# Two attention and feed-forward layers: four PSUM banks for gate and up, x transposed by DMA in the attentions, a halved last tile

**Trace summary.** One profiled execution on the slowest core, in us unless ns is written; L12 is line 12 of the kernel. 1 busy time (PEld: TensorE's weight loads), 2 busy tenths in 40 slices (PEclk: granted clock), 3 DMA queues, 4 the chain that ended last, 5 costly groups with the idle time before them and its releaser, 6 DMA issues.

```text
span 905.0 us, 10964 instructions
## 1 busy us (share of the span) xinstructions
PE 862.5 (95%) x3984; PEld 409.3 (45%) x3984; DVE 581.1 (64%) x854; ACT 489.5 (54%) x614; POOL 380.3 (42%) x219
## 2 busy tenths in 40 slices
PE   7999999879999989999999999979899999999996
PEld 4556444334444434444455544424344444444442
DVE  1477968989989978998847767767721411321155
ACT  4778788657886778578624445777620322023110
POOL 0554546656576756485660103757520221022000
PEclk9999999999999999999999999989999999999998
DMA  9950812314132132411500000322110111000111
GB/s 346 416 243 1 318 31 57 69 36 104 43 88 56 64 91 67 114 33 38 129 1 1 1 1 15 65 56 56 33 32 1 24 24 47 0 1 1 47 49 45
DMA packets 83717, 64.29 MB, mean 71 GB/s; under 512 B 75216, under 2 KB 75984, under 8 KB 80848
## 3 DMA queue, kind: packets, MB, share of 16 engines
q1 hardware_dynamic: 83088, 62.56, 23.5%
q10 hardware_dynamic: 576, 1.05, 0.4%
HBM read 41.31 MB, written 4.19 MB: 50 GB/s over the span
## 4 chain that ended last, share of the span: by engine, by line
PE 62%; DVE 17%; issue 5%; ACT 5%; DVEq 5%; POOL 4%; DMA 1%; SPq 1%; ACTq 0%; POOLq 0%
PE bank L1027 13%; PE bank L1020 13%; PE bank L1110 13%; DVE big L1310 6%; PE bank L1084 5%; PE bank L903 5%; DVEq L1311 4%; PE bank L936 3%; DVE sring L1298 3%; PE bank L915 3%; PE bank L978 3%; PE bank L955 3%; POOL attn L568 2%; PE bank L947 1%; ACT x_nat L661 1%
## 5 line engine op out<-in xcount | busy, mean ns | idle before, releaser
L1027 PE MATMUL bank<-x_reg,big 128*128 128x512 f16 x1040 | 248.0, 386 | 13.5 <-ACT sring L723 13.5
L1020 PE MATMUL bank<-x_reg,big 128*128 128x512 f16 x1040 | 242.6, 380 | 9.4 <-DVE sring L1298 9.4
L1027 PEld LDWEIGHTS bank<-x_reg,big 128*128 128x128 fp8e4 (+1 forms) x1040 | 102.2, 99 | 142.3 <-ACT sring L723 19.5
L1298 DVE SCALAR_TENSOR_TENSOR sring<-bank,u_sc,sring 128x512 f32<-128x512 f32 x108 | 80.2, 742 | 133.0 <-PE bank L1027 100.9
L1020 PEld LDWEIGHTS bank<-x_reg,big 128*128 128x128 fp8e4 (+1 forms) x1040 | 101.3, 98 | 136.6 <-DVE sring L1298 11.1
L541 POOL TENSOR_TENSOR attn<-sring,attn 128x512 f16<-128x512 f32 x64 | 114.1, 1783 | 113.0 <-ACT attn L733 109.2
L1084 PE MATMUL bank<-big,attn 128*128 128x512 fp8e4 x512 | 121.0, 379 | 3.5 <-DVE x_reg L1386 3.1
L723 ACT ACTIVATE sring<-bank,g_sc 128x512 f32<-128x512 f32 x108 | 73.1, 677 | 89.5 <-PE bank L1020 89.4
L604 POOL TENSOR_TENSOR attn<-sring,attn 128x512 f16<-128x512 f32 x24 | 34.9, 1453 | 144.6 <-ACT attn L751 144.6
L1310 DVE TENSOR_TENSOR big<-big,attn 128x1408 f32<-128x1408 f32 x42 | 89.3, 2126 | 0.8
L568 POOL TENSOR_SCALAR attn<-big 128x1408 uint8<-128x1408 f32 x36 | 72.8, 2021 | 22.1 <-ACT attn L710 12.5
(11 more groups left out here) (144 smaller groups left out, 1051.9 us busy)
## 6 DMA issues: line engine op xcount, KB each, us to landing
big<-w_in SPq DMA_DIRECT2D x24, 704.0 KB, 4.4
big<-gate_T_in SPq DMA_DIRECT2D x4, 1024.0 KB, 11.9
big<-up_T_in SPq DMA_DIRECT2D x4, 1024.0 KB, 21.6
x_nat<-x_nat_in SPq DMA_DIRECT2D x4, 1024.0 KB, 21.9
big<-down_T_in SPq DMA_DIRECT2D x4, 1024.0 KB, 19.5
x_reg<-x_T_in SPq DMA_DIRECT2D x3, 1024.0 KB, 19.8
out<-x_nat SPq DMA_DIRECT2D x3, 1024.0 KB, 3.9
x_reg<-x_T_in ACTq DMA_DIRECT2D x4, 256.0 KB, 6.0
```

Of the source, the lines that this page charges most:

```text
L1020: m = pe.matmul(gate_ps(n)[:, :], w, x, start=(i == 0), stop=(i == len(ops[0]) - 1))
L1027: m = pe.matmul(up_ps(n)[:, :], w, x, start=(i == 0), stop=(i == len(ops[1]) - 1))
L1298: STT(out=sring[:, n % 2, :], in0=up_ps(n)[:, :], scalar=sc, in1=sring[:, n % 2, :], op0=ALU.mult, op1=ALU.mult).then_inc(f.h, 1)
```

**Starting point.**

| | us |
|---|---|
| time, median of 3 runs | 906.67 (906.58 to 908.61) |
| profiled execution: time, span | 906.81, 905.0 |
| TensorE matmul busy, idle while waiting for another engine | 862.5, 28.5 |
| VectorE, ScalarE, GpSimd busy | 581.1, 489.5, 380.3 |
| 161 to 206 us (first feed-forward): TensorE, VectorE busy of 45.0 | 37.33, 41.96 |
| 530 to 648 us (second feed-forward, quantizing): TensorE, VectorE, ScalarE, GpSimd busy of 118.0 | 104.82, 87.11, 84.48, 62.50 |
| 446 to 660 us: TensorE idle until ScalarE frees an up bank, until VectorE frees a gate bank | 8.3, 4.9 |
| 648 to 897 us (second feed-forward, after it): TensorE busy of 249.0 | 248.88 |
| 12 up matmuls of one hidden tile: most tiles; after a wait of 4.35 at 597.41; after 2.75 at 636.78 | 2.76; 5.30; 4.45 |
| first matmul of the second block's first down product, starting | 668.9 |
| 16 TensorE transposes of one batch's x, three times | 1.75 each |

**Computes.**

```python
x = layernorm(x + attention(x, Wqkv0, bqkv0, Wo0, bo0))   # one head of 128, softmax over 512 keys
x = layernorm(x + ternary_ffn(x))    # hidden 2048: silu(x Wg) * (x Wu), then Wd; each weight
                                     # is sign(w) where |w| > 0.7 mean|w|, else 0, times a row scale
x = layernorm(x + attention(x, Wqkv1, bqkv1, Wo1, bo1))
x = layernorm(x + nf4_ffn(x))        # hidden 1376: silu(x W1) * (x W2), then W3; each weight is rounded
                                     # to the nearest of 16 levels times the absmax of its block of 64
```

**Change tried.** Gate and up rotate over four banks, so gate waits for the silu of the tile two before and up for the product of the tile two before. The small sums that had the fourth bank go to banks of the down product: the two maxima to Y[3] at the start of a batch, the row scales to Y[0] at tile 3 instead of 14. The three batches that TensorE transposed are split from SBUF by ScalarE and VectorE and transposed by DMA as the others are. GpSimd adds the first block's down result to x for batches 0 to 2, in place of VectorE. The last three stripes are spread over 15 hidden tiles instead of 13, and some absmax and normalizing work moves to other tiles. The last row tile's down product is computed in two halves of 256 columns, each scaled and added by itself, and the closing normalization's root takes seven VectorE instructions in place of ten.

```diff
-CUM1 = [NQ * STRIPES0 + min(NQ * STRIPES1, max(0, NQ * STRIPES1 * (n - 3) // 13)) for n in range(N1)]
+CUM1 = [NQ * STRIPES0 + min(NQ * STRIPES1, max(0, NQ * STRIPES1 * (n - 2) // 15)) for n in range(N1)]
...
-X_AT = [(0, 3, 1), (0, 9, 2), (0, 20, 3), (0, 27, 4), (0, 43, 5), (0, 58, 6), (1, 3, 9), (1, 8, 10), (1, 23, 11)]
+X_AT = [(2, 0, 0), (0, 3, 1), (0, 9, 2), (0, 20, 3), (0, 27, 4), (0, 43, 5), (0, 58, 6), (3, 0, 7), (3, TT, 8),
+        (1, 3, 9), (1, 8, 10), (1, 23, 11)]
...
-ROWS_AT = 14
-MAXROW_AT = (20, 27)
+
+
+ROWS_AT = 3
+LAST_X_AT = 18
 
 MAX_AT = {3: 1, 5: 2, 7: 3, 8: 7, 10: 4, 11: 5, 13: 6}
-MAX3_AT = {38: 0, 42: 1, 46: 2, 50: 3}
-AM3_AT = (35, 39, 43, 47)
+MAX3_AT = {40: 0, 42: 1, 44: 2, 46: 3}
+AM3_AT = (38, 41, 43, 45)
...
         def x_st(e):
 
-            reg, at = (x_reg, 2048) if e >= TT * X_NUM[11] else (w_reg, 1536)
-            at += 512 * (e % 2)
+            i = X_AT[e // TT][2]
+            if i == 0:
+                reg, at = big, 10240 + 512 * e
+            else:
+                reg, at = (big, 0) if i in (7, 8) else (x_reg, 2048) if i == 11 else (w_reg, 1536)
+                at += 512 * (e % 2)
             return view(reg, at, 256, F16), view(reg, at + 256, 256, F16)
...
-        t_ps = X[3]
-        XT = (3, 2, 0, 1)
 
         def gate_ps(n):
-            return X[(2 * n) % 3]
+            return X[(2 * n) % 4]
 
         def up_ps(n):
-            return X[(2 * n + 1) % 3]
+            return X[(2 * n + 1) % 4]
+
+        def last_ps(h):
+
+            return (Y[TT - 1], gate_ps(N1 - 1))[h][:, 0:256]
...
+                    if s == NSTR:
+
+                        wait_xt(sp, X_NUM[8])
...
+            for t in range(TT):
+                transposes(2, t + 1)
+
+            sp.wait_ge(a_tern, 8)
+            for s in range(4):
+                if s == 2:
+                    wait_xt(sp, 0)
+                sp.dma_start(amx[s], io["w12n"][s]).then_inc(s_amx[s], 16)
...
+            for t in range(2 * TT):
+                transposes(3, t + 1)
...
+            def add_x(b, tiles):
+                pool.wait_ge(x_lo_st, TT * (X_NUM[b] + 1))
+                for t in tiles:
+                    pool.wait_ge(ff[0].y_rd, TT * b + t + 1)
+                    pool.tensor_tensor(x_tile(b, t), x_tile(b, t), xs[b][:, t * H:(t + 1) * H], ALU.add).then_inc(p_add, 1)
...
+                if b and j in (2, 3):
+                    add_x(b - 1, (2 * j - 4, 2 * j - 3))
...
+                    if i == 0:
+                        act.wait_ge(a_tern, 6)
...
-            x_hi(at[0], 0)
+            for t in range(TT):
+                upper(2, t)
...
-                if b == 1:
-                    for kt in range(KT):
-                        act.wait_ge(fx_mm, kt + 1)
-                        act.activation(xh[B - 1][:, kt, :], X[XT[kt]][:, :], ACT.Copy, scale=XSCALE).then_inc(fx_hi, 1)
-                if b == 2:
-                    x_hi(at[1], 0)
+                if b in (1, 2):
+                    for t in range(TT):
+                        upper(3, TT * (b - 1) + t)
...
-                if l == 1 and b < B - 1:
+                if l == 1:
                     wait_xt(pe, X_NUM[4 + b])
-                if l == 1 and b == B - 1:
-                    pe.wait_ge(fx_lo, 4)
...
-                if n == 8:
-                    normalize(11, B - 1, range(TT))
+                if LAST_X_AT <= n < LAST_X_AT + TT:
+                    normalize(11, B - 1, (n - LAST_X_AT,))
...
-                if n == 0:
-                    pe.wait_ge(a.xlo, 4)
-                elif j == 0:
+                if j == 0:
                     wait_xt(pe, X_NUM[8 * l + b])
                 if n == 0:
                     if l == 0:
@@ -1010,19 +1013,17 @@
                     else:
                         pe.wait_ge(s_wt, 32 * NSTR)
 
-                if n == 0:
-                    pe.wait_ge(a.exp, 4 * (B - 1) + 1)
-                elif n == 1:
-                    pe.wait_ge(a.exp, 4 * (B - 1) + 3)
+                if n < 2:
+                    pe.wait_ge(a.exp, 4 * (B - 1) + 2 * n + 1)
                 else:
-                    pe.wait_ge(f.h, n - 1)
+                    pe.wait_ge(f.silu, n - 1)
...
-                if n == 0:
-                    pe.wait_ge(a.exp, 4 * (B - 1) + 2)
+                if n < 2:
+                    pe.wait_ge(a.exp, 4 * (B - 1) + 2 * n + 2)
                 else:
-                    pe.wait_ge(f.silu, n)
+                    pe.wait_ge(f.h, n - 1)
...
-                    if l == 1 and b == 1:
-                        x_transposes(B - 1, 7, fx_mm, ((a.exp, 8), (a.v_sb, 3), (a.q_sb, 3), (a.k_sb, 3)))
-                    if b == 2:
-                        x_transposes(0, 8 * l, a.xt_mm, ((a.exp, 12), (a.v_sb, 4), (a.q_sb, 4), (a.k_sb, 4)))
...
-                if k == 0:
-                    pe.wait_ge(at[0].exp, 4 * B)
-                else:
-                    pe.wait_ge(v_max, k)
                 pe.wait_ge(v_mdiag, k + 2)
-                pe.matmul(t_ps[:, 0:P], ones[:, :], mdiag[k + 1], start=True, stop=True).then_inc(t_max, 1)
+                pe.matmul(Y[3][:, 0:P], ones[:, :], mdiag[k + 1], start=True, stop=True).then_inc(t_max, 1)
...
+                    if b < 3:
+                        max_row(b - 1)
                 pe.wait_ge(f.lo, n + 1)
                 for part, ring in enumerate((hring, lring)):
                     for t in range(TT):
+                        if j == 0 and b in (1, 2) and part == 0 and t == 3:
+                            pe.wait_ge(v_max, b)
...
+            def down1_halves():
+
+                f, b, t = ff[1], B - 1, TT - 1
+                pe.wait_ge(f.y_rd, 4 * (b - 1) + t + 1)
+                pe.wait_ge(f.silu, N1)
+                for h in range(2):
+                    for j in range(NT1):
+                        rows = P if j < NT1 - 1 else LASTROWS
+                        for part, (hp, wp) in enumerate(down1_ops(b, j)):
+                            m = pe.matmul(last_ps(h), hp[0:rows, t * P:(t + 1) * P], wp[0:rows, j, h * 256:h * 256 + 256],
                                           start=(j == 0 and part == 0), stop=(j == NT1 - 1 and part == 2))
                     m.then_inc(f.d_mm, 1)
...
-                    x_lo(at[0], 0)
+                    for t in range(TT):
+                        lower(2, t)
...
-                if b >= 1 and j in (2, 3):
-                    add_x(b - 1, (2 * j - 4, 2 * j - 3))
...
+                if n == NT0 + 2:
+                    max_read(0, fac[:, 9:10])
+                if n == 2 * NT0 + 2:
+                    max_read(1, fac[:, 5:6])
...
-                if b == 1:
-                    for kt in range(KT):
-                        dve.wait_ge(fx_hi, kt + 1)
-                        STT(out=xl[B - 1][:, kt, :], in0=X[XT[kt]][:, :], scalar=XSCALE, in1=xh[B - 1][:, kt, :],
-                            op0=ALU.mult, op1=ALU.subtract).then_inc(fx_lo, 1)
-                if b == 2:
-                    x_lo(at[1], 0)
+                if b in (1, 2):
+                    for t in range(TT):
+                        lower(3, TT * (b - 1) + t)
...
+            def root(t):
+
+
+                var, y, z, _ = (nv[:, 1, k, t:t + 1] for k in range(4))
+                TS(var, mv[:, 1, t, 1:2], EPS, None, ALU.add)
+                dve.drain()
+                TS(y.bitcast(I32), var.bitcast(I32), -0.5, ROOT_BITS, ALU.mult, ALU.add)
+                dve.drain()
+                STT(out=z, in0=y, scalar=var, in1=y, op0=ALU.mult, op1=ALU.mult)
+                dve.drain()
+                STT(out=z, in0=z, scalar=-10.0 / 3.0 * ROOT_0 ** 2, in1=z, op0=ALU.add, op1=ALU.mult)
+                dve.drain()
+                STT(out=y, in0=z, scalar=5.0 * ROOT_0 ** 4, in1=y, op0=ALU.add, op1=ALU.mult)
+                dve.drain()
+                STT(out=z, in0=y, scalar=var, in1=y, op0=ALU.mult, op1=ALU.mult)
+                dve.drain()
+                STT(out=y, in0=z, scalar=-3.0 * ROOT_1 ** 2, in1=y, op0=ALU.add, op1=ALU.mult)
+                dve.drain()
+
+            def last_apply(t, h):
+                x = x_tile(B - 1, t) if h is None else x_tile(B - 1, t)[:, 256 * h:256 * h + 256]
+                TS(x, x, mv[:, 1, t, 0:1], nv[:, 1, 1, t:t + 1], ALU.subtract, ALU.mult).then_inc(ln_last, 1)
+
             def last_layernorm(t):
                 ln_stats(15, B - 1, (t,))
-                rsqrt(15, slice(t, t + 1))
-                dve.drain()
-                x = x_tile(B - 1, t)
-                TS(x, x, nv[:, 1, 1, t:t + 1], nv[:, 1, 3, t:t + 1], ALU.mult, ALU.add).then_inc(ln_last, 1)
+                root(t)
+                last_apply(t, None)
+
+            def last_half(h):
+
+                dve.wait_ge(ff[1].d_mm, 4 * B + h)
+                y, sc = ytmp[:, 256 * h:256 * h + 256], sc_bc[:, 256 * h:256 * h + 256]
+                TTo(y, last_ps(h), sc, ALU.mult).then_inc(ff[1].y_rd, 1)
+                dve.drain()
+                x = x_tile(B - 1, TT - 1)[:, 256 * h:256 * h + 256]
```

(97 more changed lines are left out.)

11 lines of the change are left out of this document (2 added, 9 removed).

**Effect.** Change in run time: +1.5%.

The changed kernel took 920.8 us (919.81 to 921.93) against 906.75 for the one before, measured with it (906.58 to 908.61): ratio 1.0151, 95% interval 1.0132 to 1.0169. It is slower by 14 us where 4 us less were forecast. The profiled execution has a span of 919.6 us.

A forecast was written before the change was run, and what follows sets the result against it. TensorE was taken to bound the kernel, idling 22.9 of 905 us on gate and up banks. Terms: 6.5 + 13 + 1.8 - 11 - 2 - 3 - 1 = 4 us saved, so 902.5 us, range 893 to 913.

The forecast's parts named there:

- 2 more for half speed: Attentions: matmuls running at half speed after waits cost 2 us, on top of the 5 and 6 us of later starts.
- the gain that was to outweigh them: Whole kernel: 6.5 us back in the first feed-forward block, 13 in the second, 1.8 at the end.
- 13 us back in the second feed-forward block: Second feed-forward block: of 13.2 us idle and 4.2 of half speed, four banks and stripes over 15 tiles return 13.
- The prediction's slower case: ScalarE's queue blocks in three attention batches, second feed-forward returns only 5 us: about 911 us; chance of slower 0.27.
- The stall for the last stripe: Second feed-forward block: last stripe ends one tile, 5.18 us, later, making a 3 us stall.
- The attentions: x tiles by DMA transpose, ScalarE waiting for landings: 5 us later in the first attention, 6 in the second.
- The first feed-forward block: First feed-forward block: 6.5 us back from four banks and Pool's 12 additions, before 1 us for the maxima.
- two maxima that move to a bank of the down product: The two maxima in Y[3] cost 1 us.
- The end: After the last matmul: the halved end and shorter root give back 1.8 us.

**Why the prediction was wrong.**

The forecast was 902.5 us, 4 us faster; measured were 920.8, 14 slower. Two things cost nearly 19 us. Both had been named ahead, the first at 11 us and 2 more for half speed, the second at a third of its size; the gain that was to outweigh them hardly came.

**The main cause, in two parts.** Transposing three batches of x by DMA inside the attentions costs 9.3 us: with TensorE's transposes put back and all else kept, the kernel took 911.5 us. Spreading the last three weight stripes over 15 hidden tiles costs 9.6 us: with 13 tiles again and all else kept, it took 911.2. With both taken back it took 901.4 us, faster than the kernel before (ratio 0.9936, interval 0.9919 to 0.9952), so the two add up, and the rest of the change, taken together, made it faster. One part of that rest, GpSimd's additions, cost about 2.5 us in the changed kernel (below).

**The step that failed: 13 us back in the second feed-forward block.** The prediction took 13.2 us of waits for banks and 4.2 us at half speed, and expected four banks and a slower pace of stripes to give back 13 of them, less 3 us for a stripe that ends a tile later. The stretch up to the block's first down product got 4.3 us longer, and the matmuls behind it 2.2. The waits for banks were the mark of another limit: in the last stripe GpSimd, ScalarE and GpSimd again wait for each other in a round of 6.58 and 6.85 us a hidden tile, against 5.18 us of TensorE. Swapping two calls in GpSimd's program, its step for the next tile ahead of its low half, cut the round: the waits for banks in this stretch fell from 10.8 to 5.0 us, and the kernel took 911.5 us, 9.3 less, with nothing else touched. Without the swap four banks hardly helped: with the stripes over 13 tiles the bank waits were 11.4 and 12.1 us in two runs, against 13.2 with three banks. The kernel before has the same order of calls, and its low halves start 7.6 us apart there, but no run swapped them in it, so that the round caused its 13.2 us too is inferred. The prediction's slower case had this block "bound by Pool and VectorE" and put it at 911 us; it named no round and gave the case the smaller chance.

**What came back there: the speed.** In the kernel before, 12 up matmuls after a wait of 4.35 us took 5.30 us instead of 2.76; with the two costly parts taken back no wait for a bank was longer than 2.74 us, no group of 12 ran slow, and the stage was 4.4 us shorter: about the 4.2 us of half speed, not the 13.2 of waiting. That the fourth bank did it, by turning long waits into short ones, is our reading; no run changed the banks alone.

**The stall for the last stripe: right kind, too small.** Forecast were 3 us, from the stripe landing 2.1 us early before and one tile of 5.18 us later now. It was 6.6 us. With 13 tiles again the stall was gone (1.3 us with TensorE's transposes back as well), so the later end of the stripe is its cause; with the round cut by the swap it stayed, at 5.9 us, so the round is not. Why it is twice the forecast no run took apart. One part the chain of waits shows: a normalization of 0.80 us on ScalarE now stands in front of the silu that VectorE's last low half waits behind. We take the rest to be that TensorE, with fewer waits in its last tiles, came earlier. The matmuls behind the stall took 2.1 us more: the first down product 30.7 us against 28.7. The granted clock averaged 0.86 from 675.6 to 700 us, so part of the stretch ran at the lower of its two levels, 1.2 instead of 2.4 GHz.

**The attentions: near in size, in part by luck.** Forecast were 5 and 6 us later and 2 at half speed, measured 3.8 to 5.4 in the first attention, by which trace of the same code one takes, and 4.65 in the second; taking the DMA transposes back gave 9.3 in all. The reason given, ScalarE waiting for a landing with its output copy behind it, is in the trace: 4.30 and 1.99 us idle, the copy at 90.36 us, TensorE waiting 3.80. But taking it away did not take the cost away: with staging buffers of their own for the x tiles ScalarE was never held up, and the kernel still took 920.4 us. The first attention got 2.2 to 3.7 us back, which the later stages lost again, and the second got nothing: there eight serial transposes of about 1.3 us set the start, and TensorE waited 2.75 and 3.00 us until the last of them must have landed. The Trainium skill's page VectorE: DVE Perf Modes, in its rules for kernel authors, says to transpose 128x128 on TensorE if a PSUM destination will do, and by DMA otherwise. The runs agree: 16 TensorE transposes of a batch took 1.75 us, the eight DMA transposes 10.47.

**The first feed-forward block: 5.5 us forecast, 0.7 measured.** Forecast were 6.5 us back from the fourth bank and from additions that GpSimd takes over, less 1 us for two maxima that move to a bank of the down product. Four banks cut the waits for gate and up banks there from 9.6 to 2.7 us, about the 6.5 expected (that the banks did it is argued from the waits; no run changed them alone). But the waits of the down product for GpSimd's low half rose from 0.3 to 8.9 us. We read this as one lateness in two places, what was late for the bank being late for the half that is made from it; that was not tested. GpSimd's new additions are part of it: with them on VectorE again this block took 351.0 instead of 353.5 us, the waits for GpSimd's low half were 6.7 us, and the kernel took 918.2. The two maxima cost nothing: TensorE waits 2.4 us there for VectorE, where it waited 3.1 for VectorE's scaling before. The prediction counted the additions only as relief for VectorE, and left out that ScalarE's steps and TensorE's operands stand behind GpSimd in program order.

**The end: 1.8 us forecast, 1.15 measured.** The sum was a little too large, the mechanism right: with the shorter root and the halves the last VectorE instructions start 3.6 us after the last matmul instead of 5.0; the last tile's matmuls in halves of 256 columns took 7.4 us instead of 7.3.

**What to carry to other kernels.**

A wait for a buffer tells who is late, not that there are too few buffers: before adding one, follow the late engine's instructions over one period and see whether its round with the others is longer than the period. Here, with a round of up to 6.85 us against 5.18, four banks waited nearly as long as three had, and swapping two lines to break the round was worth 9.3 us. Moving work to an idle engine or queue puts it into that queue's order, so count what stands behind it, and how long its pieces take one after another, before counting what the busy engine saves.

**What the runs showed of the hardware that was not expected.**

A DMA transpose of 128x512 float16 within SBUF, 131 KB, took 1.27 us of the queue (median of 24) and eight of them 10.47 us, so about 100 GB/s when they follow one another, and 2.5 us from issue to landing. The Trainium skill's page Advanced Engine Details and Errata, section X-Bar Transpose (TRN2), gives 350 to 400 GB/s as the expected bandwidth; at this size and in series the traces show about a quarter of it, and here the measurement decides.

Idle time alone did not say whether the matmuls behind it would be slow. After a wait of 2.00 us at the same matmul of the second block, the next 12 gate matmuls took 2.75 us in the changed kernel (first two rows) and 4.44 us in the run that gave the transposed x tiles staging buffers of their own (next two rows):

```profile
567.31 0.71 PE L1063 MATMUL bank<-big,ones 128*128 128x128 f32 x4 [2.00 <-DVE big L1518]
567.86 2.75 PE L1021 MATMUL bank<-x_reg,big 128*128 128x512 f16 x12
...
566.70 0.71 PE L1066 MATMUL bank<-big,ones 128*128 128x128 f32 x4 [2.00 <-DVE big L1521]
567.25 4.44 PE L1024 MATMUL bank<-x_reg,big 128*128 128x512 f16 x12
```

After longer waits the next group was slow in most cases (6.19 us for 8 matmuls that take 3.60, after a wait of 3.80 in the changed kernel; 5.30 for 12 that take 2.76, after 4.35 in the kernel before), but not in all. In the run with the additions on VectorE the same 8 matmuls took 3.70 us after a wait of 3.81:

```profile
90.61 3.70 PE L994 MATMUL bank<-w_reg,attn 128*128 128x512 f32 x8 [3.81 <-ACT attn L677]
```
